# Normalising from the sums: the last layer norm reads its input where it was made, and the last pair goes stream by stream

**Profile.** The page is one execution under the profiler, slowest core; times in us unless marked ns, Lnnn a source line. Parts: engine busy times, 40 slices in busy tenths (PEclk is TensorE's granted clock), DMA queues, the critical chain, the costliest instruction groups (busy, mean ns, idle before and its releaser), DMA issues.

```text
span 1894.9 us, 25507 instructions
## 1 busy us (share of the span) xinstructions
PE 1393.5 (74%) x5340; PEld 1061.6 (56%) x5340; DVE 1483.8 (78%) x9227; ACT 740.9 (39%) x2162; POOL 210.1 (11%) x870
## 2 busy tenths in 40 slices
PE   6888998988887777777774233312588899999996
PEld 5766776766766556566553022201456567575845
DVE  7888887887887888888788999999956556565656
ACT  3333333333332333333333133332404566666665
POOL 3111111111111111111113000000040000000000
PEclk9999999999999999999998565655889999999998
DMA  5000000000000000000000000000000000000000
GB/s 149 1 1 1 1 1 1 1 1 1 1 1 1 1 1 1 1 1 1 1 1 1 0 0 1 1 0 1 0 1 0 1 1 23 1 23 0 10 13 23
DMA packets 13367, 12.79 MB, mean 7 GB/s; under 512 B 768, under 2 KB 10144, under 8 KB 13216
## 3 DMA queue, kind: packets, MB, share of 16 engines
q1 hardware_dynamic: 13216, 11.23, 2.1%
HBM read 7.03 MB, written 4.19 MB: 6 GB/s over the span
## 4 chain that ended last, share of the span: by engine, by line
DVE 53%; PE 38%; issue 5%; ACT 4%; DVEq 0%; DMA 0%; ACTq 0%
PE bank L1151 14%; PE bank L925 11%; DVE rowD L1538 4%; PE bank L872 3%; DVE a_gain L1420 3%; DVE sc L1403 3%; DVE q L1552 3%; DVE wk L1385 3%; DVE xst L1340 2%; DVE AE L1413 2%; DVE sc L1366 2%; PE bank L1161 2%; DVE sc L1447 2%; DVE z_low L1408 2%; DVE sc L1309 2%
## 5 line engine op out<-in xcount | busy, mean ns | idle before, releaser
L872 PE MATMUL bank<-ident,AE 128*128 128x128 f32 x383 | 148.4, 457 | 156.3 <-DVE AE L1413 141.3
L925 PEld LDWEIGHTS bank<-AE 128*128 128x128 f32 x764 | 182.6, 320 | 89.3 <-DVE AE L1450 89.3
L935 PE MATMUL bank<-AE,yc 128*128 128x2 f32 x764 | 203.8, 360 | 29.6 <-DVE yc L1340 13.5
L925 PE MATMUL bank<-AE 128*128 128x2 f32 (+31 forms) x764 | 215.2, 404 | 8.5
L638 ACT ACTIVATE sc<-sc 128x1 f32<-128x1 f32 x254 | 51.5, 203 | 429.7 <-DVE sc L1366 429.7
L935 PEld LDWEIGHTS bank<-AE,yc 128*128 128x128 f32 x764 | 181.9, 319 | 64.2 <-DVE yc L1340 44.3
L1035 PE MATMUL bank<-dx,pair_bf 128*128 128x448 bf16 (+1 forms) x54 | 26.3, 487 | 216.5 <-DVE dx L1504 216.5
L644 ACT ACTIVATE v_raw<-I_tile,AE,NB 128x1 f32<-128x1 f32 x254 | 98.1, 386 | 202.7 <-DVE NB L1314 202.5
L872 PEld LDWEIGHTS bank<-ident,AE 128*128 128x128 f32 x383 | 60.2, 197 | 184.9 <-DVE AE L1413 182.8
L929 PE MATMUL bank<-AE,I_tile 128*128 128x2 f32 (+30 forms) x492 | 149.6, 395 | 0.0
L939 PE MATMUL bank<-yc,I_tile 128*128 128x1 f32 x508 | 143.6, 352 | 0.0
(11 more groups left out here) (482 smaller groups left out, 3280.8 us busy)
## 6 DMA issues: line engine op xcount, KB each, us to landing
out_dram<-xs SPq DMA_DIRECT2D x16, 256.0 KB, 2.4
adj_sb<-in_adj_dram SPq DMA_DIRECT2D x1, 256.0 KB, 2.8
b_bc<-in_L_gnn_b_dram SPq DMA_DIRECT2D x2, 64.0 KB, 4.2
W1s<-in_L_gnn_W_dram SPq DMA_DIRECT2D x1, 64.0 KB, 2.5
W2s<-in_L_gnn_W_dram SPq DMA_DIRECT2D x1, 64.0 KB, 2.4
Wg0s<-in_L_gnn_Wg_dram SPq DMA_DIRECT2D x1, 64.0 KB, 2.3
Wg1s<-in_L_gnn_Wg_dram SPq DMA_DIRECT2D x1, 64.0 KB, 2.1
bg_bc<-in_L_gnn_bg_dram SPq DMA_DIRECT2D x1, 64.0 KB, 5.1
```

Source lines behind the costliest of these rows:

```text
L872: ins = nc.tensor.transpose(banks[j % 2][:, t * P:(t + 1) * P], AE[:, t, here_a(j):here_a(j) + 1].to_broadcast([P, P]), ident[:])
L925: ins = nc.tensor.matmul(out_g, AE[:, t, place:place + 1].to_broadcast([P, P]), pairs_in(t), start=(t == t0), stop=(t == T - 1))
L935: ins = nc.tensor.matmul(banks[odd][:, N:N + 2], yc[odd][:, 0, t:t + 1].to_broadcast([P, P]), AE[:, t, place:place + 2], start=(t == t0), ...
```

**Timings so far.**

| | before |
|---|---|
| median of three runs | 1896.39 us |
| lowest, highest | 1894.65 us, 1896.85 us |
| the profiled execution, its time | 1896.58 us |
| the profiled execution, its span | 1894.9 us |
| TensorE (PE) busy | 1393.5 us, 74% of the span |
| VectorE (DVE) busy | 1483.8 us, 78% |
| ScalarE (ACT) busy | 740.9 us, 39% |
| share of the chain that ended last | DVE 53%, PE 38%, issue 5%, ACT 4% |
| a store of 256 KB, issue to landing | 2.4 us |

**Computes.**

```python
# x: (32, 256, 128) float32, adj: (256, 256)
x = layernorm(x + L0(x, adj))     # spectral filter: eigenvectors U of the normalised Laplacian of adj
x = layernorm(x + L1(x, adj))

def L1(x, adj):
    h = relu(einsum('ts,bsh->bth', adj, x @ Wg0 + bg0))
    h = relu(einsum('ts,bsh->bth', adj, h @ Wg1 + bg1))
    for p in 1..4:                # windows of p steps along the 256 positions, an LSTM over each window
        h[:, p-1::p, :] = last hidden state of lstm(Wih[p-1], Whh[p-1], windows(h, p))
    return h

def layernorm(x):                 # over the 128 features
    return (x - mean(x)) / sqrt(var(x) + 1e-5)
```

**Patch.** The sums are no longer copied back into `xs` in the second layer: `first_tile` and `last_tile` read them in `xws[s]` and write `xs`. In the last pair the marker that tells ScalarE of ready statistics is set after each stream, and root, inverse and pieces are done for each stream by itself; the order on VectorE is statistics of stream 0, sums of stream 1, inverse of stream 0, statistics of stream 1, pieces of stream 0, inverse and pieces of stream 1.

```diff
@@ -282,6 +282,12 @@
 
         FIRST_TAKEN = [k for k, job in enumerate(JOBS) if job[0] == 3][0]
         TAKEN = NJ - FIRST_TAKEN
+
+        def both_streams(i):
+            return slice(i * 2 * C, (i + 1) * 2 * C)
+
+        def one_stream(i, s):
+            return slice((i * 2 + s) * C, (i * 2 + s + 1) * C)
 
         def taken_before(i, s, k):
 
@@ -779,20 +785,19 @@
                             nc.scalar.activation(here, here, ACT.Identity, bias=x1_shift[:, t, b:b + 1],
                                                  scale=rstd[:, t, b:b + 1]).then_inc(x1_saved, 1)
 
-            def last_root(i):
-
-                act.wait_ge(x2_stats, i + 1)
-                here = slice(i * 2 * C, (i + 1) * 2 * C)
-                nc.scalar.activation(rsq[:, :, here], MV[:, :, here, 1], ACT.Sqrt,
+            def last_root(post, batches):
+
+                act.wait_ge(x2_stats, post + 1)
+                nc.scalar.activation(rsq[:, :, batches], MV[:, :, batches, 1], ACT.Sqrt,
                                      bias=eps_col[:, 0:1]).then_inc(x2_root, 1)
 
-            def last_tile(i):
-
-                act.wait_ge(shift_ready, i + 1)
-                for b in range(i * 2 * C, (i + 1) * 2 * C):
-                    here = xs[:, 1, b * D:(b + 1) * D]
-                    nc.scalar.activation(here, here, ACT.Identity, bias=shift[:, b:b + 1],
-                                         scale=rstd[:, 1, b:b + 1]).then_inc(out1_ready, 1)
+            def last_tile(post, i, s):
+
+                act.wait_ge(shift_ready, post + 1)
+                for c in range(C):
+                    b = (i * 2 + s) * C + c
+                    nc.scalar.activation(xs[:, 1, b * D:(b + 1) * D], xws[s][:, 1, c * D:(c + 1) * D], ACT.Identity,
+                                         bias=shift[:, b:b + 1], scale=rstd[:, 1, b:b + 1]).then_inc(out1_ready, 1)
 
             def input_copies(i, s):
 
@@ -813,7 +818,7 @@
                         nc.scalar.activation(axT[s][:, 2 * t:2 * t + 2, :].rearrange("p c n -> p (c n)"),
                                              banks[4 * s + 2 + t][:, :], ACT.Copy).then_inc(ax_saved, 1)
                 if i > 0:
-                    last_root(i - 1)
+                    last_root(i - 1, both_streams(i - 1))
                 else:
                     x1_roots(PAIRS - 1)
                 for s in range(2):
@@ -822,7 +827,8 @@
                         nc.scalar.activation(ahT[s][:, 2 * t:2 * t + 2, :].rearrange("p c n -> p (c n)"),
                                              banks[4 * s + 2 + t][:, :], ACT.Copy).then_inc(ah_saved, 1)
                 if i > 0:
-                    last_tile(i - 1)
+                    for s in range(2):
+                        last_tile(i - 1, i - 1, s)
                 for k, s in ORDER:
                     wd, step, _, _, shape = JOBS[k]
                     if (k, s) == (NJ - 1, 1) and i + 1 < PAIRS:
@@ -842,8 +848,9 @@
                     act.wait_ge(cell_ready, jobs_before(i, k, s) + 1)
                     nc.scalar.activation(shaped(tcell[s], shape), shaped(cell[s], shape),
                                          ACT.Tanh).then_inc(tanh_ready, 1)
-            last_root(PAIRS - 1)
-            last_tile(PAIRS - 1)
+            for s in range(2):
+                last_root(PAIRS - 1 + s, one_stream(PAIRS - 1, s))
+                last_tile(PAIRS - 1 + s, PAIRS - 1, s)
 
         @block.tensor
         def _(pe):
@@ -1883,19 +1890,21 @@
             dve.wait_ge(rsum_saved, 2)
             net(V.tensor_scalar(h2_bias[:], rsum_bc[:], bg1_col[:, 0:1], None, ALU.mult))
 
-            def stats(chain, c, xw=xw):
+            def stats(chain, c, xw, keep):
 
                 for t in range(T):
                     for b in range(C):
                         V.bn_stats(st6[:, t * C + b, :], xw[:, t, b * D:(b + 1) * D]).then_inc(chain.sem, 1)
                         chain.n += 1
                 dve.wait_ge(chain.sem, chain.base + chain.n)
-                for t in range(T):
-                    V.tensor_scalar(xs[:, t, bass.ds(c * CW, CW)], xw[:, t, :], 1.0, None,
-                                    ALU.mult).then_inc(chain.sem, 1)
+                if keep:
+                    for t in range(T):
+                        V.tensor_scalar(xs[:, t, bass.ds(c * CW, CW)], xw[:, t, :], 1.0, None,
+                                        ALU.mult).then_inc(chain.sem, 1)
+                    chain.n += T
                 for i in range(T * C):
                     V.bn_aggr(mvc[:, i, :], st6[:, i, :]).then_inc(chain.sem, 1)
-                chain.n += T + T * C
+                chain.n += T * C
                 dve.wait_ge(chain.sem, chain.base + chain.n)
                 chain(V.tensor_scalar(MV[:, :, bass.ds(c * C, C), :].rearrange("p t c k -> p t (c k)"),
                                       mvc[:].rearrange("p (t c) k -> p t (c k)", t=T), 1.0, None, ALU.mult))
@@ -1907,7 +1916,7 @@
             def pair_stats(i):
 
                 for s in range(2):
-                    stats(net, i * 2 + s, xw1[s])
+                    stats(net, i * 2 + s, xw1[s], True)
                 V.tensor_copy(sm[:, i:i + 1], sm[:, 4:5]).then_inc(x1_stats, 1)
 
             def x1_inverse(i):
@@ -1933,20 +1942,19 @@
             pair_stats(PAIRS - 1)
             fin = Chain(dve, fin_link)
 
-            def last_inverse(i):
-
-                here = slice(i * 2 * C, (i + 1) * 2 * C)
-                dve.wait_ge(x2_root, i + 1)
-                fin(V.reciprocal(rstd[:, :, here], rsq[:, :, here]))
-                V.scalar_tensor_tensor(out=shift[:, here], in0=MV[:, 1, here, 0], scalar=-1.0, in1=rstd[:, 1, here],
+            def last_inverse(post, batches):
+
+                dve.wait_ge(x2_root, post + 1)
+                fin(V.reciprocal(rstd[:, :, batches], rsq[:, :, batches]))
+                V.scalar_tensor_tensor(out=shift[:, batches], in0=MV[:, 1, batches, 0], scalar=-1.0, in1=rstd[:, 1, batches],
                                        op0=ALU.mult, op1=ALU.mult).then_inc(shift_ready, 1)
 
-            def first_tile(i):
-
-                for b in range(i * 2 * C, (i + 1) * 2 * C):
-                    here = xs[:, 0, b * D:(b + 1) * D]
-                    V.tensor_scalar(here, here, MV[:, 0, b:b + 1, 0], rstd[:, 0, b:b + 1], ALU.subtract,
-                                    ALU.mult).then_inc(out_ready, 1)
+            def first_tile(i, s):
+
+                for c in range(C):
+                    b = (i * 2 + s) * C + c
+                    V.tensor_scalar(xs[:, 0, b * D:(b + 1) * D], xws[s][:, 0, c * D:(c + 1) * D], MV[:, 0, b:b + 1, 0],
+                                    rstd[:, 0, b:b + 1], ALU.subtract, ALU.mult).then_inc(out_ready, 1)
 
             def add_inputs(i, s):
 
@@ -1971,8 +1979,9 @@
                     for t in range(T):
                         V.tensor_scalar(h1[s][:, t, :], h1[s][:, t, :], 0.0, None, ALU.max).then_inc(h1_saved, 1)
                 if i > 0:
-                    last_inverse(i - 1)
-                    first_tile(i - 1)
+                    last_inverse(i - 1, both_streams(i - 1))
+                    for s in range(2):
+                        first_tile(i - 1, s)
                 else:
                     x1_inverse(PAIRS - 1)
                     for b in range((PAIRS - 1) * 2 * C, B):
@@ -2015,14 +2024,19 @@
                         dve.wait_ge(hid_ready, jobs_before(i, k, s) + 1)
                         for nwd, nstep, nseq, _, nshape in JOBS[k + 1:k + 2 + wd]:
                             V.tensor_copy(shaped(taken[s][nstep], nshape), nseq(hc[s])).then_inc(taken_ready[s], 1)
-                for s in range(2):
-                    if s == 1:
-                        add_inputs(i, 1)
-                    dve.wait_ge(x2_ready, 1 + (i * 2 + s + 1) * T)
-                    stats(fin, i * 2 + s, xws[s])
-                V.tensor_copy(sm[:, i:i + 1], sm[:, 4:5]).then_inc(x2_stats, 1)
-            last_inverse(PAIRS - 1)
-            first_tile(PAIRS - 1)
+                dve.wait_ge(x2_ready, 1 + (i * 2 + 1) * T)
+                stats(fin, i * 2, xws[0], False)
+                if i == PAIRS - 1:
+                    V.tensor_copy(sm[:, i:i + 1], sm[:, 4:5]).then_inc(x2_stats, 1)
+                add_inputs(i, 1)
+                if i == PAIRS - 1:
+                    last_inverse(i, one_stream(i, 0))
+                dve.wait_ge(x2_ready, 1 + (i * 2 + 2) * T)
+                stats(fin, i * 2 + 1, xws[1], False)
+                V.tensor_copy(sm[:, 5:6], sm[:, 4:5]).then_inc(x2_stats, 1)
+            first_tile(PAIRS - 1, 0)
+            last_inverse(PAIRS, one_stream(PAIRS - 1, 1))
+            first_tile(PAIRS - 1, 1)
 
 
 # ---- launch: one core; inputs and outputs as the reference has them ----
```

**Effect.** The edit hardly moved the run time (-0.22%).

The changed kernel takes 1892.05 us (median of 13 runs, 1890.18 to 1893.08), the kernel before 1896.39 us (13 runs, 1894.65 to 1897.23); the ratio is 0.9978, 95% interval 0.9969 to 0.9986. That is 4.3 us less, where 5.9 were forecast. The profiled execution took 1892.42 us, its span is 1890.7 us.

What follows compares the result with a forecast made beforehand. The prediction took VectorE to set the pace around the change. Three boundaries give 4.2 us and the end about 1.7, in sum -5.9 us: 1890.5 us, with a range from 1889.0 to 1893.3.

Steps and rivals of the forecast that it cites:

- VectorE in the chain before: Between two pairs, VectorE holds the chain of waits, including both double copies; without them it arrives about 1.4 us sooner.
- Nothing overtakes them: At each boundary, TensorE's matmul results would be ready before VectorE's bias step, so TensorE starts some 1.4 us sooner.
- The end: After the last pair's hidden state, four terms (copies, ScalarE's pieces, hidden root, added VectorE work) give about -1.7 us.
- ScalarE's part: At the end, only the second stream's four of ScalarE's eight last pieces (3.19 us) remain: -1.6 us.
- the price of splitting: At the end, first stream's VectorE pieces precede the last reciprocal (+1.1 us); small instructions issued again add about +0.6.
- what the root hides: At the end, the second root is hidden behind the first stream's VectorE pieces: about -0.4 us.
- the first stream's extra marker, reciprocal and shift: At the end, these small instructions are issued once more, costing about +0.6 us with their gaps.
- The way to slower: Table loads at the end (+3.8 us) and boundaries merely exchanging copies for waits on TensorE: 1898.5 us; slower: chance 0.04.
- faster by over 0.2%: For the whole kernel, a time lower by more than 0.2%, given chance 0.82; within 0.2% had 0.14.

**Why the prediction was right in direction and too low.**

The change made the kernel faster by 4.3 us, from 1896.39 to 1892.05 (ratio 0.9978, 95% interval 0.9969 to 0.9986). **The main cause is that VectorE's copies of the sums back into `xs` are gone from the stretch in which TensorE and the last stores wait for VectorE.** With the copies alone put back at the three boundaries between pairs, read by nobody, the time from one pair's last hidden state to the next pair's rises from 99.50 to 100.36 us, where it was before, and only 1.9 us of the gain are left. Of these the missing copies of the last pair give 1.35, by the trace of a run with the last pair's streams done together again.

- **VectorE in the chain before: right.** Each boundary's chain went through the copies, and VectorE was done with them 1.35 us sooner (1.4 were forecast).
- **"Nothing overtakes them": wrong, and this is the step that failed.** The prediction held that TensorE's results would be ready whenever VectorE came, and took 1.4 us from each boundary; 0.84 came, three times, so 1.7 us in all were missing. It read the 16 matmuls with `Wg0` (1584.03, 1.95 us in the trace before) as both streams' and put the first stream's half at 1585.0. They are the first stream's alone (the program issues eight products for each stream, and the trace lists two instructions for each): that stream's second tile is ready only as they end, and another 1.95 us for the second stream follow before TensorE is free. So VectorE, coming 1.35 us sooner, lost 0.5 us of this waiting for the two tiles, its ReLU began 0.84 us sooner, and TensorE's products with adj start as the second stream's matmuls end. The two limits lie about 0.1 us apart (the ReLU ends at 1587.77, the products start at 1587.87), so neither alone can be named.
- The prediction could have had the number: before, TensorE's weight load at this place waited 0.83 us for VectorE. At this place, where TensorE's work before did not wait for VectorE in either trace, taking time off VectorE can give back no more than this idle time of the engine that takes over.
- Three runs show the bound. With another 1.3 us of work taken off VectorE at each boundary (the aggregation of the statistics left out) the period stayed at 99.52 us, and VectorE waited 1.29 us for TensorE's first tile. With 1.73 us taken off TensorE instead (half of one product with adj left out) the period fell by 0.48 us, to 99.02, and the chain went back to VectorE. With that relief and the copies made, it was 100.32 us at the one boundary where TensorE kept its clock, as before the change. The copies' 1.35 us are thus 0.84 that TensorE let through and about 0.5 that it hid.
- **The end: right in mechanism, 2.0 us for a forecast 1.7.** ScalarE's last piece ends 2.10 us sooner. With the two streams of the last pair done together again, 1.35 of these remain, so the copies bring 1.35 (forecast 1.4) and the split 0.75 (forecast 0.3). ScalarE's part was as forecast (1.54 for 1.6); the price of splitting, the first stream's pieces on VectorE and the second set of small instructions, less what the root hides, was 1.54 - 0.75 = 0.8 us where 1.3 was set. Part of the difference is in the first stream's extra marker, reciprocal and shift, set at 0.6: VectorE begins the second stream's statistics 4.59 us after the last hidden state in the changed kernel and 4.31 with the streams together, so they cost 0.28. The split's 0.75 shrank to about 0.5 at the end of the span, mostly because the last store was issued 0.33 us after ScalarE's last piece and, with the streams together, 0.19.
- **The way to slower did not occur.** It wanted two things: table loads at the end, and boundaries at which VectorE merely exchanged its copies for a wait on TensorE. The second came true in part (the 0.5 us above); the first did not. Root and scaling alternate on ScalarE at the end, and the only table load in that stretch is the 1.28 us one before the first root, which nobody waits for. The Trainium skill says in "ScalarE: Activation LUTs", section "Table sets: the hidden batching unit", that cheap functions such as identity are in every set; the trace agrees, with one load for two roots and eight scalings.
- In sum: 5.9 forecast, less 1.7 from the boundaries, plus 0.3 from the end, is 4.5, and the medians differ by 4.3. About 3.9 of the 4.5 are the missing copies' (2.5 and 1.35), the rest the split's. The range held the time because it had been drawn wider on the side of a boundary that gives less than its copies; that the end gave 0.3 more than forecast was luck and hid part of the miss. That the kernel is faster is shown; that it is faster by over 0.2%, as was forecast, is not settled, since the interval reaches from 0.14% to 0.31%.

**What to carry to other kernels.**

Before you credit a removal on one engine with its whole duration, look at the engine that takes over behind it and read its idle time at that place: as long as its own earlier work does not wait for what you remove, that is the most that can come back, and the rest turns into a wait the other way. Count the matmuls of a row against the program to know which tile they make, since one row's end may be the tile you wait for. A split of the last stage by halves is paid for in instructions issued twice; here it brought 0.75 us at the last piece and about 0.5 at the end of the span, which the runs' times cannot resolve and a trace with a fixed mark can.

**What the runs showed of the hardware that was not expected.**

With half a product less and the copies made, TensorE stood idle for 2.36 us at a boundary. In two of three boundaries the granted clock, 1.00 during the idle time, then fell to 0.50 (1.2 GHz for 2.4 GHz) while the next matmuls ran: 16 of them took 5.41 us instead of 3.72, and the boundary lasted 1.69 us longer. At the third, after an idle time of 2.35 us, it stayed at 1.00. So with the copies made, leaving out half a product made the kernel slower: 1897.43 us, against 1893.48 with the copies alone on the same chip. With half of the product left out and no copies made TensorE idled for 1.01 us at the first boundary, and these matmuls took 3.72 us.

The same stands at the end of all seven traces, where nothing was left out of TensorE's work: it idles for 2.21 to 2.23 us before the last pair's eight transposes. The granted clock behind that was 0.50 in the kernel before and 1.00 in the kernel after (timelines):

```profile
1879.64 1.97 PE L1177 MATMUL bank<-ident,G 128*128 128x128 f32 x8 [2.22 <-DVE G L2012]
...
1877.41 1.09 PE L1184 MATMUL bank<-ident,G 128*128 128x128 f32 x8 [2.22 <-DVE G L2021]
```

In the five other traces the eight took 1.95 and 1.97 us (0.51 and 0.50), 1.09 us twice (1.00) and 1.43 us (0.72 in the mean). In the kernel before, the slower eight cost nothing, since VectorE takes these tiles at 1882.63 and TensorE had ended at 1881.61; so they are no part of what the change gave. After an idle time of this length the granted clock thus fell in some of these places and not in others, and it cost time only where the next step waited for TensorE; what decides between the cases was not tried. The Trainium skill says in "TensorE: Matmul & The Clock Gate", section "What's actually happening", that the array runs at either of these two rates, by how busy it has lately been; the rows agree with the two rates.
